# A four-layer network on eight cores: one outer index per tile in layer 2's gated memory, and fp4 rounding by clamped parts

**Profile.** How to read it: one execution, slowest core, us unless ns; L and a number is a source line. 1 busy time by engine, 2 the same in 40 slices (tenths; PEclk the granted TensorE clock), 3 DMA queues, 4 the chain that set the end, 5 groups by cost and what they waited for, 6 DMA issues and landing times. The chain is left out here.

```text
span 665.1 us, 6819 instructions; the slowest of 8 cores (658.5 to 665.1 us)
## 1 busy us (share of the span) xinstructions
PE 563.5 (85%) x1762; PEld 262.9 (40%) x1762; DVE 486.2 (73%) x967; ACT 338.8 (51%) x710; POOL 276.2 (42%) x273
## 2 busy tenths in 40 slices
PE   3878788898987988778999997999389988969978
PEld 2445343333543433354444543333235333423433
DVE  3798886657868777445769463496865769999996
ACT  0446688564567896314231212454233869666540
POOL 0472234333974453200000000242003888989994
PEclk9997697878986889857999998799686988979889
DMA  8950002221222113150121100000003413332220
GB/s 236 350 199 0 1 0 49 47 48 41 40 56 49 40 41 72 33 176 0 49 93 48 48 0 1 0 0 0 1 0 126 140 59 91 100 123 63 64 62 17
DMA packets 43430, 42.70 MB, mean 64 GB/s; under 512 B 35800, under 2 KB 36064, under 8 KB 42624
## 3 DMA queue, kind: packets, MB, share of 16 engines
q1 hardware_dynamic: 43392, 42.26, 22.6%
HBM read 33.53 MB, written 0.34 MB: 51 GB/s over the span
## 5 line engine op out<-in xcount | busy, mean ns | idle before, releaser
L2399 DVE TENSOR_TENSOR_SCAN s_ss_st<-s_ss_da,s_banks 128x512 f32<-128x512 f32 x64 | 75.3, 1208 | 1.4 <-ACT s_ss_da L2322 0.4
L648 POOL TENSOR_SCALAR s_exps<-s_exps,s_inv 128x512 bf16<-128x512 bf16 x64 | 45.0, 711 | 61.9 <-DVE s_inv L718 61.9
L960 POOL TENSOR_TENSOR s_loc_work<-s_loc_work,s_loc_tot 128x384 f32<-128x384 f32 x32 | 27.9, 872 | 49.5 <-DVE s_loc_tot L1094 49.5
L701 DVE TENSOR_SCALAR_CACHE_REDUCE s_scores<-s_att_s 128x512 bf16<-128x512 f32 x64 | 43.5, 680 | 5.7 <-PE s_att_s L593 5.6
L2587 PE MATMUL s_banks<-s_hid,s_experts 128*128 128x512 f32 x64 | 35.4, 682 | 13.1 <-DVE s_norm_sq L2649 13.1
L269 POOL TENSOR_TENSOR s_sc_n_rstd<-s_sc_n_var,held_pack 128x4 f32<-128x4 f32 x3 | 3.0, 1007 | 101.6 <-DVE s_sc_n_var L263 101.6
L2467 POOL TENSOR_TENSOR s_ss_hc<-s_ss_st,s_ss_cs 128x512 f32<-128x512 f32 x32 | 40.6, 1268 | 8.7 <-DVE s_ss_st L2399 8.6
L624 ACT ACTIVATE s_exps<-s_scores 128x512 bf16<-128x512 bf16 x64 | 39.8, 622 | 6.7 <-DVE s_scores L704 6.5
L2472 POOL TENSOR_TENSOR s_ss_hc<-s_ss_st,s_ss_cs 128x512 f32<-128x512 f32 x31 | 40.3, 1301 | 3.6 <-DVE s_ss_st L2399 3.6
L1494 DVE TENSOR_TENSOR s_hid<-s_gate,s_u_ps 128x512 f32<-128x512 f32 x32 | 22.0, 686 | 25.2 <-PE s_u_ps L1413 22.2
L634 ACT ACTIVATE s_junk_act<-s_exps 128x512 bf16<-128x512 bf16 x64 | 39.5, 618 | 0.1
(11 more groups left out here) (475 smaller groups left out, 1353.7 us busy)
## 6 DMA issues: line engine op xcount, KB each, us to landing
s_ss_cs<-held_c SPq DMA_DIRECT2D x32, 256.0 KB, 3.3
s_experts<-in_moe SPq DMA_DIRECT2D x8, 768.0 KB, 4.3
held_pack<-in_pack SPq DMA_DIRECT2D x1, 4947.5 KB, 40.8
s_experts<-in_moe SPq DMA_DIRECT2D x8, 512.0 KB, 5.5
held_pack_early<-in_pack_early SPq DMA_DIRECT2D x1, 3050.0 KB, 26.9
held_pack_early<-in_pack_early SPq DMA_DIRECT2D x1, 1357.0 KB, 9.1
held_packb<-in_packb SPq DMA_DIRECT2D x1, 1320.2 KB, 14.6
held_pack_early<-in_pack_early SPq DMA_DIRECT2D x1, 1024.0 KB, 17.1
```

The costliest lines, as they stand in the source:

```text
L648: pool.tensor_scalar(row, row, self.stat(self.inv, u), 1.0, ALU.mult, ALU.mult).then_inc(self.scaled, 1)
L701: dve.tensor_scalar(row, self.s_ps[u % 2][:, :], 1.0, MASKED, ALU.mult, ALU.max, accum_out=top).then_inc(self.s_copied, 1)
L2399: dve.tensor_tensor_scan(self.st[:, r, c, way], self.da[:, u % self.DEEP, c, way], self.dbu[:, c, way], 0.0, ALU.mult, ALU.add).then_inc(s ...
```

**Old kernel.**

| what | before |
|---|---|
| time, median of 3 runs (lowest to highest) | 663.91 us (663.18 to 665.8) |
| profiled execution: its time, and the slowest core's span | 666.9 us, 665.1 us |
| PE / DVE / ACT / POOL busy over the span | 563.5 / 486.2 / 338.8 / 276.2 us |
| layer 2 on VectorE, from the last write of `xn` to the last addition to `x` | 417.9 to 497.7 us of the span |
| DVE busy in 424.4 to 454 / 454 to 468.4 / 468.4 to 493.2 us | 26.81 / 6.83 / 23.77 us |

**Reference program.**

```python
def _L2_attn_ref(x, ...):              # H = 16 heads, d = 8
    q, k, v = x @ Wq.T, x @ Wk.T, x @ Wv.T          # each [b, t, 16, 8]
    surprise = sigmoid(relu(x @ Wm1.T + bm1) @ Wm2.T + bm2)     # one per head
    decay = 1.0 - surprise
    def step(state, inp):              # state [b, h, 8, 8], over the tokens
        state = state * dt[..., None, None] + gt[..., None, None] * (kt[..., :, None] * vt[..., None, :])
        yt = jnp.einsum('bhd,bhde->bhe', qt, state)
    y = ys @ Wproj.T
    yn = _rms_norm(y)
    return y + square(relu(yn @ Wfc.T)) @ Wcp.T

_GRID = [0.0, 0.5, 1.0, 1.5, 2.0, 3.0, 4.0, 6.0]
_MID = [0.25, 0.75, 1.25, 1.75, 2.5, 3.5, 5.0]
def fp4_quant_dequant(x):              # blocks of 16 along the last dim
    scale = jnp.maximum(jnp.max(jnp.abs(xb), axis=-1, keepdims=True) / 6.0, 1e-12)
    idx = jnp.searchsorted(_MID, jnp.abs(xb / scale))
    return _GRID[idx] * jnp.sign(xn) * scale

def _L2_ffn_ref(x, w_gate, w_up, w_down):     # inner width 352
    h = silu(fp4_linear(x, w_gate)) * fp4_linear(x, w_up)
    return fp4_linear(h, w_down)
```

**Patch.** A tile of the memory now holds one outer index (t = 0..7) for all 16 heads and the 8 inner indices. The weights of k, q and the gate are read with a stride of 8 columns, so k, q, gate, decay and the product of gate and k are made once; only v is made for each tile, in two alternating banks. `proj` and the gate's bias are loaded in that order of rows by 16 DMAs at the start of the layer. VectorE waits within a tile from product to scan to product. GpSimd has one small instruction in place of eight products. The fp4 grid value is made as a sum of three clamped and rounded parts (rounding by adding and taking away a large constant) in place of seven comparisons; this acts on the weights in layer 1 too. The interleaving of the two branches goes by listed places (`by_place`) rather than by costs.

```diff
@@ -87,6 +86,17 @@
     while going:
         lane = min(going, key=lambda g: (g[2] + 0.5 * g[1][0]) / g[3] if g[1] else 1.0)
         lane[2] += lane[1].pop(0) if lane[1] else 0.0
+        if next(lane[0], going) is going:
+            going.remove(lane)
+
+
+def by_place(*lanes):
+
+    going = [[program, list(places)] for program, places in lanes]
+    while going:
+        lane = min(going, key=lambda g: g[1][0] if g[1] else 1.0)
+        if lane[1]:
+            lane[1].pop(0)
         if next(lane[0], going) is going:
             going.remove(lane)
...
@@ -1568,26 +1578,26 @@
     done(dve.tensor_reduce(scale, per_block(a), AX_X, ALU.max))
     done(dve.tensor_scalar(scale, scale, 1.0 / 6.0, 1e-12, ALU.mult, ALU.max))
     done(dve.reciprocal(inv, scale))
+    done(dve.tensor_scalar(inv, inv, TIES_DOWN, None, ALU.mult))
     yield
     done(dve.tensor_tensor(per_block(a), per_block(a), spread(inv), ALU.mult))
-    done(dve.tensor_scalar(scale, scale, 0.5, None, ALU.mult))
+    done(dve.tensor_scalar(c, a, 2.0, TO_HALVES, ALU.min, ALU.add))
     yield
-    done(dve.tensor_scalar(c, a, FP4_MID[6], 2.0, ALU.is_gt, ALU.mult))
-    for mid in FP4_MID[5:3:-1]:
-        done(dve.scalar_tensor_tensor(c, a, mid, c, ALU.is_gt, ALU.add))
+    done(dve.tensor_scalar(d, a, 2.0, 4.0, ALU.max, ALU.min))
+    done(dve.tensor_scalar(d, d, TO_ONES, TO_ONES + 2.0, ALU.add, ALU.subtract))
     yield
-    done(dve.tensor_scalar(c, c, 2.0, None, ALU.mult))
-    for mid in FP4_MID[3:1:-1]:
-        done(dve.scalar_tensor_tensor(c, a, mid, c, ALU.is_gt, ALU.add))
+    done(dve.scalar_tensor_tensor(c, c, TO_HALVES, d, ALU.subtract, ALU.add))
     yield
-    for mid in FP4_MID[1::-1]:
-        done(dve.scalar_tensor_tensor(c, a, mid, c, ALU.is_gt, ALU.add))
+    done(dve.tensor_scalar(d, a, 4.0, TO_TWOS, ALU.max, ALU.add))
+    done(dve.scalar_tensor_tensor(c, d, TO_TWOS + 4.0, c, ALU.subtract, ALU.add))
     yield
     done(dve.tensor_tensor(per_block(sign), per_block(sign), spread(scale), ALU.mult))
     dve.tensor_tensor(sign, sign, c, ALU.mult).then_inc(out, 1)
     yield
+TO_HALVES, TO_ONES, TO_TWOS = 1.5 * 2.0 ** 22, 1.5 * 2.0 ** 23, 1.5 * 2.0 ** 24
+TIES_DOWN = 1.0 - 2.0 ** -23
 FP4_STEPS = 6
@@ -1615,10 +1626,9 @@
         done = Chain(dve, self.dve_done)
         for i, (src, _dst, _down) in enumerate(self.parts):
             n = src.shape[1]
-            yield from fp4(done, src, self.a[:, i % 2, 0:n], self.c[:, 0:n], self.sc, n // QB, (self.abs_ready, 2 * i + 2),
+            yield from fp4(done, src, self.a[:, i % 2, 0:n], self.c[:, 0:n], self.d[:, 0:n], self.sc, n // QB, (self.abs_ready, 2 * i + 2),
                            self.q_ready)
             dve.wait_ge(self.q_ready, i + 1)
-        done(dve.tensor_scalar(w("bm2"), w("bm2"), 0.5, None, ALU.mult))
         dve.wait_ge(self.exp_ready, 2)
         for d in "fb":
             done(dve.tensor_scalar(w(f"{d}alog"), w(f"{d}alog"), -1.0, None, ALU.mult))
...
@@ -1683,52 +1693,63 @@
-    COSTS = [1] * (ST + 3) + [2] * 6
-    LAG = 3
+    PLACES = [0.10] + [0.15 + 0.036 * t for t in range(D2 + 1)] + [0.50, 0.51, 0.56, 0.63, 0.68, 0.97]
+    RUN = P // D2
     def __init__(self, k, s, banks):
         w, self.k = k.w, k
         sb = lambda n, sh=(P, T): s.sb(f"gm_{n}", list(sh))
         self.k_ps, self.v_ps, self.g_ps, self.q_ps, self.y_ps = banks
+        self.v_banks = (self.v_ps, self.k_ps)
         self.y, self.hm, self.hid = sb("y"), sb("hm", (HID2, T)), sb("hid", (P, NF, T))
-        self.th, self.g, self.ks, self.kv, self.d, self.st, self.qs = (
-            sb(n, (P, 2, T)) for n in ("th", "g", "ks", "kv", "d", "st", "qs"))
...
+        self.th, self.g, self.d, self.kg = (sb(n) for n in ("th", "g", "d", "kg"))
+        self.kv, self.st, self.qs = (sb(n, (P, 2, T)) for n in ("kv", "st", "qs"))
+        self.proj, self.bias = sb("proj", (P, D2, P)), sb("bias", (P, 1))
...
+    def sync(self, sp):
+
+        at, pack = columns(packed_f32())[0], self.k.ins["pack"]
+        for j in range(ST):
+            rows, lo = slice(j * self.RUN, (j + 1) * self.RUN), at["bm2"][0] + j
+            sp.dma_start(self.bias[rows, :], pack[0:P:D2, lo:lo + 1], allow_slow_non_contiguous=True).then_inc(self.bias_loaded, 16)
+        for j in range(ST):
+            rows, lo = slice(j * self.RUN, (j + 1) * self.RUN), at["proj"][0] + j * P
+            sp.dma_start(self.proj[rows, :, :], pack[:, lo:lo + P].rearrange("(a t) m -> a t m", t=D2)).then_inc(self.proj_loaded, 16)
+
+    def tensor_v(self, pe, t):
+
+        pe.matmul(self.v_banks[t % 2], self.k.w("v2")[:, t:ST * P:D2], self.k.xn[:, :], start=True, stop=True).then_inc(self.v_in, 1)
     def tensor(self, pe):
         k, w = self.k, self.k.w
         pe.matmul(self.y_ps[0:HID2, :], w("m1"), k.xn[:, :], start=True, stop=True).then_inc(self.m_in, 1)
-        for i in range(ST + self.LAG):
-            if i < ST:
-                cut = slice(i * P, (i + 1) * P)
-                if i >= 1:
-                    pe.wait_ge(self.k_out, i)
-                pe.matmul(self.k_ps, w("k2")[:, cut], k.xn[:, :], start=True, stop=True).then_inc(self.k_in, 1)
-                if i >= 1:
-                    pe.wait_ge(self.kv_out, i)
-                pe.matmul(self.v_ps, w("v2")[:, cut], k.xn[:, :], start=True, stop=True).then_inc(self.v_in, 1)
-                if i == 0:
-                    pe.wait_ge(self.hm_out, 1)
+        pe.matmul(self.k_ps, w("k2")[:, 0:ST * P:D2], k.xn[:, :], start=True, stop=True).then_inc(self.k_in, 1)
+        pe.wait_ge(self.hm_out, 1)
+        pe.matmul(self.g_ps, w("m2")[0:HID2, 0:ST * P:D2], self.hm[:, :], start=True, stop=True).then_inc(self.g_in, 1)
+        self.tensor_v(pe, 0)
+        pe.matmul(self.q_ps, w("q2")[:, 0:ST * P:D2], k.xn[:, :], start=True, stop=True).then_inc(self.q_in, 1)
+        yield
+        for t in range(D2 + 1):
+            if t + 1 < D2:
+                if t == 0:
+                    pe.wait_ge(self.kg_out, 1)
                 else:
-                    pe.wait_ge(self.th_out, i)
-                pe.matmul(self.g_ps, w("m2")[0:HID2, cut], self.hm[:, :], start=True, stop=True).then_inc(self.g_in, 1)
-            j = i - self.LAG
-            if j >= 0:
-                pe.wait_ge(self.qs_out, j + 1)
-                pe.matmul(self.y_ps, w("proj")[:, j * P:(j + 1) * P], self.qs[:, j % 2, :],
-                          start=(j == 0), stop=(j == ST - 1)).then_inc(self.y_in, 1)
-            j = i - 1
-            if 0 <= j < ST:
-                if j >= 1:
-                    pe.wait_ge(self.qs_out, j)
-                pe.matmul(self.q_ps, w("q2")[:, j * P:(j + 1) * P], k.xn[:, :], start=True, stop=True).then_inc(self.q_in, 1)
+                    pe.wait_ge(self.kv_out, t)
+                self.tensor_v(pe, t + 1)
+            if t == 1:
+                pe.wait_ge(self.proj_loaded, 16 * ST)
+            if t >= 1:
+                pe.wait_ge(self.qs_out, t)
+                pe.matmul(self.y_ps, self.proj[:, t - 1, :], self.qs[:, (t - 1) % 2, :],
+                          start=(t == 1), stop=(t == D2)).then_inc(self.y_in, 1)
             yield
         yield
         yield from self.norm.tensor(pe)
@@ -1750,27 +1771,15 @@
         w = self.k.w
         act.wait_ge(self.m_in, 1)
         act.activation(self.hm[:, :], self.y_ps[0:HID2, :], ACT.Relu, bias=w("bm1")[0:HID2, :]).then_inc(self.hm_out, 1)
-        for i in range(ST + self.LAG):
-            if i < ST:
-                b = i % 2
-                act.wait_ge(self.k_in, i + 1)
-                if i >= 2:
-                    act.wait_ge(self.kv_out, i - 1)
-                act.activation(self.ks[:, b, :], self.k_ps, ACT.Copy).then_inc(self.k_out, 1)
-
-                act.wait_ge(self.g_in, i + 1)
-                if i >= 2:
-                    act.wait_ge(self.d_out, i - 1)
-                act.activation(self.th[:, b, :], self.g_ps, ACT.Tanh, bias=w("bm2")[:, i:i + 1], scale=0.5).then_inc(self.th_out, 1)
-                act.wait_ge(self.th_out, i + 1)
-                if i >= 2:
-                    act.wait_ge(self.gated, i - 1)
-                act.activation(self.g[:, b, :], self.th[:, b, :], ACT.Identity, bias=w("half"), scale=0.5).then_inc(self.g_out, 1)
-                if i >= 2:
-                    act.wait_ge(self.st_out, i - 1)
-                act.activation(self.d[:, b, :], self.th[:, b, :], ACT.Identity, bias=w("half"), scale=-0.5).then_inc(self.d_out, 1)
-            yield
-        act.wait_ge(self.y_in, ST)
+        act.wait_ge(self.bias_out, 1)
+        act.wait_ge(self.g_in, 1)
+        act.activation(self.th[:, :], self.g_ps, ACT.Tanh, bias=self.bias[:, :], scale=0.5).then_inc(self.th_out, 1)
+        act.wait_ge(self.th_out, 1)
+        act.activation(self.g[:, :], self.th[:, :], ACT.Identity, bias=w("half"), scale=0.5).then_inc(self.g_out, 1)
+        act.activation(self.d[:, :], self.th[:, :], ACT.Identity, bias=w("half"), scale=-0.5).then_inc(self.d_out, 1)
+        for _ in range(D2 + 2):
+            yield
```

(102 more changed lines are left out.)

**Effect.** The kernel now needs 2.4% less time.

The changed kernel takes 649.77 us (median of all 6 runs; 665.03 us for the kernel before beside it on the same chip). The ratio is 0.9761, with a 95% interval from 0.9733 to 0.979. Every ratio in this document leaves out the runs in which the cores of one die or of both ran at a lower granted clock and took longer, while the medians hold all runs.

What follows compares the result with a forecast made beforehand. Layer 2's middle was taken as bound by VectorE and TensorE together, with VectorE then waiting on TensorE's matmuls. Savings of 8 + 5 + 3 + 0.5 less 2 made 14.5 us, so 650 us, range 644 to 656 us.

Steps and rivals of the forecast that it cites:

- VectorE's work falls by 8 us: Layer 2: memory tiles 3.4 us dearer, hidden part 5 us and input's quantisation 6.5 us cheaper, about 8 us less VectorE work.
- The hidden part: Layer 2, quantising the hidden part: 8.6 us a tile against 11.2, 5 us less for both tiles.
- The input's quantisation: Layer 2, quantising the input with GpSimd quiet: 7 us against 13.5, so 6.5 us less.
- The memory's tiles: Layer 2, VectorE operations waiting for one another: about 2.7 us a tile against 2.35 overlapped, 3.4 us dearer in all.
- The waits inside fall by 5 us: Layer 2, 454 to 468.4 us: VectorE's waits for TensorE's matmuls fall by about 5 of their 7.5 us.
- the start comes 3 us sooner: Start of layer 2: VectorE begins about 3 us sooner, since the input's quantisation goes first.
- 2 us are lost to TensorE's clock: Layer 2, first tiles and closing transposes: with less work TensorE's granted clock may stay low longer, 2 us taken back.
- Layer 1 brings 0.5 us: Layer 1: the cheaper quantisation of weights lies beside TensorE's work and brings perhaps 0.5 us.
- The way to the other side: Layer 2: TensorE and ScalarE wait for reordered proj and bias; with a low clock all 15 us go, for 666 us.

**Why the prediction was right, and which of its steps were not.**

The forecast was 650 us (644 to 656 us) from 663.9 us, a fall of 14.5 us; measured were 649.8 us against 665.0 us for the kernel before beside it, a fall of 15.3 us and a ratio of 0.9761.

**The main cause.** Layer 2 went from 79.5 to 62.8 us. VectorE is its longest chain on both sides; its work fell from 60.1 to 52.4 us and its waits from 19.4 to 10.4 us. The two parts have different sources. The work falls by the rounding: by 7.2 us with the new rounding alone in the old kernel, and by 7.1 us when the comparisons are put back into the changed one. The waits fall by the tiles and the order: with these and the old comparisons the layer took 71.0 us, 8.5 us less than before, 0.7 us of it work. Apart they give 3.7 and 8.5 us, together 16.7 us. With the rounding alone the layer fell only by 3.7 us, to 75.85 us, since 3.95 us came back as waits inside the layer: 1.3 us ahead of the first product of the fp4 branch's hidden part, behind the stretch where TensorE is nearly full too, and 2.85 us ahead of the memory branch's closing addition (the second of the three to `x`), less 0.2 us elsewhere. The new tiles on top, still in the old order, brought 5.6 us (70.23 us), with 3.94 us of wait ahead of that addition; the new order brought the last 7.4 us (62.80 us) and leaves no wait there. Taken away last, from the full change, the rounding is worth 8.2 us: 7.1 us of work and 2.7 us of slower closing matmuls, less 1.6 us of other waits. Relieving TensorE alone, by cutting the repeated matmuls for k, gate and q to 16 of 512 tokens, brought 3.1 us. The tiles without the new rounding in the old order, and the order alone, were not run.

**VectorE's work falls by 8 us: right in the sum (7.8), with two terms off.** The hidden part was put at 8.6 us a tile against 11.2; in the trace after, a tile runs from 467.03 to 475.69 us, 8.66 us. The input's quantisation was put at 13.5 before and 7 after; its instructions add up to 13.5 us before, 8.59 us with the new tiles and the comparisons, and 6.57 us after. So 4.9 of the 6.9 us come with the new tiles, where GpSimd is quiet, and 2.0 from the rounding. That GpSimd's products lengthen them is shown: with eight products given to GpSimd again the layer took 3.0 us more, all of it VectorE's work. The memory's tiles were mis-sized: 2.7 us each were forecast, 2.84 us measured, since 0.10 to 0.11 us lie between product and scan and again between scan and product, where the forecast had 0.12 us for all three gaps of a tile. With the product of gate and k (0.72 us) the memory is 4.6 us dearer than the overlapped 18.8 us, not 3.4 us. So on VectorE's work the new tiles and the quiet GpSimd nearly cancel: 4.9 us less and 4.6 us more.

**The waits inside fall by 5 us, the start comes 3 us sooner: right in direction, with the waits mis-sized.** The waits inside fell by 5.8 us (9.93 to 4.11) and the start by 3.15 us (5.68 to 2.53). But the forecast took the loss to the clock (2 us, below) off apart, and the measured 5.8 us has it inside: with that loss given back they are 2.13 us, 7.8 us less than before. So the layer was forecast at 14 us less and gave 16.7 us. The reason given for the start, that the input's quantisation goes first, is shown by the changed kernel with the old order: VectorE then stood 7.03 us for the gate. Not foreseen: the order is also worth 3.1 us of waits behind the start, since it brings the closing chain of the memory branch forward, under VectorE's work.

**2 us are lost to TensorE's clock: right in size, wrong in half of its place.** The loss is in the first tiles: the transposes of the quantised input and the two matmuls behind them took 1.06, 1.54 and 1.38 us, against 0.60, 0.86 and 0.76 us with three matmuls that nobody reads put ahead of them, and with those the layer took 2.05 us less. Behind idle gaps of 1.99 and 0.96 us TensorE was at the lower of its two levels (1.2 GHz of 2.4) there, with a mean granted clock of 0.57 from 431 to 437 us; with the gaps filled it stayed at the upper (1.00). By the Trainium skill, "TensorE: Matmul & The Clock Gate", section "What's actually happening", "the default state is throttled, and activity releases the throttle"; the trace agrees, as more matmuls made the stretch shorter. The closing transposes, where I expected the other part of the loss, kept the upper level: VectorE's last wait is 3.79 us as before (3.78). It is 6.53 us in the changed kernel with comparisons put back, where TensorE idles 3.7 us ahead of them, so the fear was of a real thing that the faster rounding keeps away.

**Layer 1 brings 0.5 us: wrong.** Layer 1 took 0.21 us more (115.82 to 116.03 us), and the way from it through the barrier and the norm to `xn` of layer 2 0.68 us more (7.36 to 8.04). Behind the barrier TensorE came 0.3 us later to its first matmuls and was slower in them (2.04 against 1.67 us on the same core). The 16 new loads at that point are not the reason by themselves: with loads, tiles and order kept and only the comparisons put back, both numbers are the old ones, 115.82 and 7.38 us. With the rounding alone they are 116.06 and 7.59 us. So the 0.21 us come with the new rounding; of the 0.68 us it alone brings 0.23 us, and the rest comes only with rounding and the remaining change together. By what mechanism is open. The saved VectorE work in layer 1 gave nothing, as VectorE waits there for TensorE: 6.48 us ahead of that layer's last steps after, 6.23 us before.

**The sum came out close by some luck.** Layer 2 gave 2.7 us more than forecast, while layer 1 and the way behind it took 0.9 us more time where 0.5 us less was forecast, so two errors of opposite sign met.

**The way to the other side** was that the reordered weights arrive late. It did not come: the eight pieces of the bias and the eight of `proj` landed in 1.7 and 2.5 us (medians), all issued by 420.73 us of the span; GpSimd had scaled the bias at 416.83 us, before the layer began, and TensorE needed `proj` first at 431.36 us.

**What to carry to other kernels.**

What one engine saves can turn into its waiting for another: the rounding alone gave half of the 7.2 us that it saved, and TensorE's relief alone 3.1 us. Price the parts of such a change together, and after shortening one branch look where the other branch's closing chain stands: moving it forward, with an earlier start, was worth 7.4 us here. Work that is taken from a helper engine can be worth more on its neighbour than on itself: 4.9 us of VectorE's work went with the tiles that leave GpSimd quiet, which paid for the 4.6 us that the new tiles cost it. After taking matmuls away, read the duration of the remaining ones: short idle gaps ahead of a chain that another engine waits for cost 2 us here, and three useless matmuls in these gaps gave them back.

**What the runs showed of the hardware that was not expected.**

- VectorE beside GpSimd: a scaling of 128x512 in float32 takes 0.43 us alone, 1.14 to 1.15 us beside eight back-to-back products on GpSimd (9.53 us for all, 1.04 us the median of one), and took 1.43 us in the kernel before. A product of two tensors in SBUF, one of them small and spread over blocks, took 0.69 us beside them in the run with the eight products, no longer than alone, but 1.69 us at another place in the kernel before.
- In these rows the instruction that started later is the long one. In the kernel before (core 1, lines of GpSimd's and VectorE's timelines), a GpSimd product that started beside a scan took 2.11 us, against 1.27 us for a free one, while the scan kept its 1.22 us; the scaling and the product that VectorE started beside a running GpSimd product took 1.42 and 1.69 us:

```profile
437.41 1.22 DVE L1819 TENSOR_TENSOR_SCAN s_gm_st<-s_gm_d,s_gm_kv 128x512 f32<-128x512 f32 x1
437.57 2.11 POOL L1791 TENSOR_TENSOR s_gm_kv<-s_gm_kv,s_gm_g 128x512 f32<-128x512 f32 x1 [3.13 <-DVE s_gm_kv L1812]
438.55 1.42 DVE L1579 TENSOR_SCALAR s_f_c<-s_f_c 128x512 f32<-128x512 f32 x1
...
447.71 2.02 POOL L1791 TENSOR_TENSOR s_gm_kv<-s_gm_kv,s_gm_g 128x512 f32<-128x512 f32 x1 [2.77 <-ACT s_gm_g L1768]
448.59 1.69 DVE L1586 TENSOR_TENSOR s_f_xt<-s_f_xt,s_f_sc 128x512 f32<-128x512 f32 x1
```

- The unharmed 0.69 us fits this: that product started on VectorE at 422.09 us, and the GpSimd product that started at 422.10 us took 1.58 us, the longest of the eight. By the Trainium skill, "GPSIMD Engine Reference", section "Specifications", GpSimd shares its interfaces to SBUF with VectorE and contends with instructions in a two-port mode or with two SBUF inputs. The rows of products and scans with two SBUF inputs agree; whether the scalings, with one input, run in such a mode is shown by no run here.
- Useless matmuls made the layer 2.05 us shorter, seen on all eight cores in one profiled execution (60.32 to 61.00 us, against 62.79 to 63.36 us); the whole kernel's gain from them was not measured.
